# Four buffers in place of two for the weights of the down projection

## The edit

The down weights get four SBUF buffers in turn, in place of two. The two new ones lie in a part of AR2 that the FFN did not use, and their loads count on the semaphores qXT0 and qXT1. The load of chunk ic now waits for the matmuls of chunk ic-4, not ic-2.

```diff
-    wdb = [AR2[:, 24576:25600].bitcast(F16), AR2[:, 25600:26624].bitcast(F16)]
+    wdb = [AR2[:, 24576:25600].bitcast(F16), AR2[:, 25600:26624].bitcast(F16),
+           AR2[:, 28672:29696].bitcast(F16), AR2[:, 29696:30720].bitcast(F16)]
+    wd_sem = ["qWD0", "qWD1", "qXT0", "qXT1"]
...
-            wsl = ic % 2
+            wsl = ic % 4
...
-            if ic >= 2:
-                w.append(("tM", e_wd[ic - 2]))
+            if ic >= 4:
+                w.append(("tM", e_wd[ic - 4]))
             elif k > 0:
-                w.append(("tM", e_wd_prev.get(30 + ic)))
-            ld = b.dma("sync", f"qWD{wsl}",
+                w.append(("tM", e_wd_prev.get(28 + ic)))
+            ld = b.dma("sync", wd_sem[wsl],
                        mk("dma_start", out=wdb[wsl],
                           in_=s_wd2t[ic * 128:(ic + 1) * 128, :]),
                        waits=w)
...
-                    w0 = [(f"qWD{wsl}", ld), (xqT_sem[ts_], ld_t)] + (bw(bank) if ic == 0 else [])
+                    w0 = [(wd_sem[wsl], ld), (xqT_sem[ts_], ld_t)] + (bw(bank) if ic == 0 else [])
```

## What the kernel has to compute

```python
x = x + attn(layernorm(x))           # one head of 1024, windows of 2048 rows
h = layernorm(x)
def bitlinear(x, w):                 # x in 255 levels per row, w in {-1, 0, 1} times a scale
    return einsum('bsi,oi->bso', act_quant(x), weight_quant(w))
gate = silu(bitlinear(h, w_gate))    # 1024 -> 4096
up = bitlinear(h, w_up)              # 1024 -> 4096
x = x + bitlinear(gate * up, w_down) # 4096 -> 1024
```

## Where the time went without the edit

| | before |
|---|---|
| time, median of 2 runs | 3409.93 us |
| profiled execution, its time | 3424.29 us |
| profiled execution, span of the slowest core (core 7) | 3422.7 us |
| spans of the 8 cores | 3371.0 to 3422.7 us |
| mean granted TensorE clock, core 7 | 0.829 |
| busy TensorE / VectorE / ScalarE | 26% / 46% / 8% |
| loads of `s_wd2t` | 128 of 256 KB, 2.9 us from issue to landing |

### One profiled run, no edit

One profiled execution on the slowest core, in us unless ns is written; L12 is line 12 of the kernel. 1 busy time (PEld: TensorE's weight loads), 2 busy tenths in 40 slices (PEclk: granted clock), 3 DMA queues, 4 the chain that ended last, 5 costly groups with the idle time before them and its releaser, 6 DMA issues.

```text
span 3422.7 us, 23222 instructions; the slowest of 8 cores (3371.0 to 3422.7 us)
## 1 busy us (share of the span) xinstructions
PE 886.5 (26%) x3852; PEld 431.3 (13%) x3852; DVE 1587.6 (46%) x3100; ACT 278.5 (8%) x378; POOL 273.1 (8%) x424
## 2 busy tenths in 40 slices
PE   1122120000000000030000000193197188449625
PEld 1122120000000000000000000041042033114202
DVE  4544552333333323323334577746837725744850
ACT  0000000000000000000000000042131122113100
POOL 1111111000000000003333200000000000000000
PEclk9999999999999999955555555596599689769968
DMA  4444454333354333328885411353155354454635
GB/s 119 121 135 129 123 146 153 124 96 97 92 115 112 93 88 92 89 55 185 192 176 132 107 46 37 102 144 81 50 146 128 101 166 125 122 156 128 160 105 154
DMA packets 487118, 404.31 MB, mean 118 GB/s; under 512 B 252481, under 2 KB 424513, under 8 KB 484930
## 3 DMA queue, kind: packets, MB, share of 16 engines
q10 hardware_dynamic: 235008, 176.23, 20.4%
q1 hardware_dynamic: 236034, 163.66, 18.7%
q0 software_dynamic: 15936, 62.93, 5.0%
HBM read 251.67 MB, written 96.47 MB: 102 GB/s over the span
## 4 chain that ended last, share of the span: by engine, by line
DVE 35%; DMA 26%; PE 15%; ACTq 8%; issue 8%; SPq 2%; POOL 2%; DVEq 1%; ACT 1%; POOLq 0%
DVE AR L35 18%; PE pb L35 15%; ACTq L35 8%; DVE p0scr L35 8%; DMA wstg<-w_up 5%; DMA wstg<-w_down 5%; DMA wstg<-w_gate 4%; DVE svec L35 3%; DMA AR<-s_wg 2%; DMA AR<-s_wu 2%; DVE p0f L35 2%; SPq L35 2%; POOL AR L35 2%; DVE qi L35 2%; DVEq L63 1%
## 5 line engine op out<-in xcount | busy, mean ns | idle before, releaser
L35 PE MATMUL pb<-AR 128*128 128x512 bf16 (+1 forms) x3072 | 731.1, 389 | 1140.3 <-DMA AR<-s_wg2t 844.3
L35 PEld LDWEIGHTS pb<-AR 128*128 128x128 bf16 (+1 forms) x3072 | 304.3, 99 | 1567.7 <-issue 1237.4
L35 DVE TENSOR_TENSOR AR<-AR 128x1024 f16<-128x1024 f16 (+2 forms) x464 | 295.5, 637 | 385.6 <-ACT AR L35 273.3
L35 DVE TENSOR_SCALAR p0scr<-wstg,tcols 128x1024 bf16<-128x1024 f32 x192 | 144.5, 753 | 534.3 <-DMA wstg<-w_down 184.7
L35 PE MATMUL pb<-ones_cf,xstage 128*128 128x1 f32 x512 | 113.4, 351 | 410.9 <-DVE xstage L35 410.9
L35 DVE SCALAR_TENSOR_TENSOR p0f<-wstg 128x512 f32<-128x512 f32 x192 | 132.9, 692 | 147.0 <-DMA wstg<-w_gate 45.9
L35 PEld LDWEIGHTS pb<-ones_cf,xstage 128*128 128x128 f32 x512 | 111.6, 330 | 412.6 <-issue 412.6
L35 DVE TENSOR_SCALAR AR<-AR 128x1024 f16<-128x1024 f16 x320 | 136.6, 427 | 35.0 <-DVE AR L35 1.4
L35 DVE TENSOR_REDUCE svec<-AR 128x1 f32<-128x512 f16 (+1 forms) x160 | 126.8, 792 | 28.1 <-DMA AR<-s_x 10.7
L35 ACT ACTIVATE svec<-svec 128x1 f32<-128x1 f32 x32 | 6.5, 203 | 1610.4 <-DVE svec L35 1390.2
L35 PE MATMUL pb<-AR,colsum_cb 128*1 128x512 f16 x32 | 18.2, 621 | 439.9 <-DVE colsum_lo L35 404.3
(11 more groups left out here) (107 smaller groups left out, 731.7 us busy)
## 6 DMA issues: line engine op xcount, KB each, us to landing
wstg<-w_gate ACTq DMA_DIRECT2D x256, 128.0 KB, 2.9
wstg<-w_up ACTq DMA_DIRECT2D x256, 128.0 KB, 2.9
wstg<-w_down ACTq DMA_DIRECT2D x256, 128.0 KB, 2.9
AR<-s_wg2t SPq DMA_DIRECT2D x256, 128.0 KB, 2.9
AR<-s_wu2t SPq DMA_DIRECT2D x256, 128.0 KB, 3.2
AR<-s_wd2t SPq DMA_DIRECT2D x128, 256.0 KB, 2.9
AR<-x_full POOLq DMA_DIRECT2D x64, 256.0 KB, 4.7
AR<-s_x SPq DMA_DIRECT2D x64, 256.0 KB, 4.0
```

The costliest lines, as they stand in the source:

```text
L35: return getattr(E, meth)(*args, **kw)
```

## Forecast, written ahead of the run

The prediction took VectorE to bound the first three down projections and waits for weights to hold up the last. 17.6 us of waits less about 3 gave 3409.9 - 14.5 = about 3395 us, range 3365 to 3425 us.

## Timing with the edit

The edit saved 0.93% of the run time.

| | before | after |
|---|---|---|
| time, median of all executions beside each other | 3422.25 us (42) | 3406.04 us (43) |
| ratio, 95% interval | | 0.9907 (0.9882 to 0.9932) |
| profiled execution, its time | 3424.29 us | 3394.42 us |
| profiled execution, spans of the 8 cores | 3371.0 to 3422.7 us | 3361.2 to 3392.8 us |

The account below looks back on a forecast made before the run.

Parts of the forecast that it names:

- only the last projection is exposed: Down projections: three run under the next block's quantization and gain only idle time; only the last, 86.00 us, can gain.
- the two buffers, and not the transfers or SyncE, set the pace: Last down projection: each load waits for the chunk two before; TensorE waits 17.6 us in 27 waits.
- SyncE's issuing: Last down projection: about 52 us of issuing in 86 us, so four buffers let SyncE run ahead of TensorE's 68 us.
- 17.6 us of waits, less 3 us: Last down projection: weight waits won back, except about 3 us for first chunks and uneven landings; gain 14.5 us.
- TensorE's busy time: Last down projection: TensorE is busy for 67.78 of 86.00 us, and the same matmuls remain after the change.
- The rival on the clock: Last down projection: at clock 0.81 its 256 matmuls take 96 us, kernel about 3420 us; no chance of its own given.
- the transfers had room: Last down projection: DMA share 0.62 would become about 0.78 in 68 us, with the same bytes.

## Review

### Why the prediction was right, and what it sized wrong

**The main cause.** The last of the four down projections is the only one with nothing running beside it. With two weight buffers a load was issued only when the matmuls two chunks back were done, so two chunks cost one round trip: about 2.8 us from issue to landing, 2.05 us of matmuls and a hand-over of about 0.3 us, 5.2 us, or 2.6 us a chunk (2.7 us measured over the whole stage, at a clock of 0.82 in its first 16 us), while the matmuls of a chunk need 2.0 us. With four buffers the loads run ahead and the matmuls nearly alone set the pace: from first to last matmul 86.5 us before, 66.9 us after. With four buffers in that projection alone it took 66.2 us and the kernel 0.9879 of the time before; with four buffers in the three others alone the projection took 86.2 us and the kernel 1.0017.

**That only the last projection is exposed** was right. The first three run under the quantization of the next block, and their evictions stand behind it on VectorE. In the third TensorE's waits for weights fell from 24.7 to 7.3 us and the stage around it stayed at 284 us (284.4 before, 284.3 after).

**That the two buffers, and not the transfers or SyncE, set the pace** was right, and the number of buffers shows it: one gives 203.0 us, two 86.5, three 67.5, four 66.9. The round trip of 5.2 us over three is 1.7 us, under the 2.0 us of a chunk's matmuls, so the fourth buffer finds little left to hide: 0.6 to 1.3 us. What the forecast took as fixed was SyncE's issuing, 52 us in the stage (86.0 less 33.8 us of waiting); with four buffers it is about 62 us of 67.5 (less 5.9 us of waiting), so the room was smaller than forecast, but it was enough.

**The size of the gain** was forecast too small: 14.5 us, and the stage gave 19.6 us. What was mis-sized is the sum "17.6 us of waits, less 3 us", and 3.4 of the 5.1 us that are missing are a term that it put at nothing: TensorE's busy time was taken as fixed at 68 us, but it fell from 67.7 to 64.3 us, with the same 256 matmuls and nearly the same granted clock (0.97 and 0.98). Matmuls overlap, and a run of eight between two pauses takes 2.0 to 2.2 us, where forty in a row took 9.74 us, 1.95 us for eight. Put otherwise, a matmul is recorded with 376 ns and adds 0.24 us in a row, so each pause shows about 0.13 us more of the one ahead of it; 22 pauses fewer (27 before, 5 after) are an estimated 2.9 us. The rest is the waits: the idle time of the stage was 18.8 us in the median core (86.5 less 67.7), of which 2.6 us are left (66.9 less 64.3), so 16.2 us came back and not 14.5. The Trainium skill, Perfetto Trace Analysis, "Identifying the Most-Contended Engine", says that matmul busy share doesn't measure how close TensorE is to its limit, because matmuls are pipelined; the 3.4 us of busy time that went away with the pauses agree.

**The predicted time**, 3395 us, lies 11 us under the measured median of 3406.04 us, inside the range of 3365 to 3425 us. The distance is that of the base: 3409.93 us was the median of two executions, and 42 of them give 3422.25 us. The range is 60 us wide, three times the gain, so that the time falls into it says little of the mechanism; the stage lengths do.

**The ratio** of 0.9907 is 32 us, more than the 19.6 us that the stage gave; 19.6/3422 is a ratio of 0.9943, just above the interval (0.9882 to 0.9932), and the forecast of -0.4% lies above it too. The two measures that use every execution side with the stage: the mean time fell by 19.1 us (0.9944) and the mean span over all cores by 19.9 us, and no other stage from the end of the second block's quantization on changed by more than 0.8 us. The ratio leaves part of the executions out, and more of the longer ones after than before, which accounts for most of the difference. So the change is worth about 20 us, 0.6%, and not 32.

**The rival on the clock** (closed gaps bring the last projection to the pace of the third, at a clock of 0.81, and 256 matmuls at 376 ns take 96 us) was wrong three times. The clock did not fall: 0.98 in the stage. The 0.81 was a mean over 98 us in which TensorE worked, at 0.97, and 55 us in which it stood still, at 0.53. And 376 ns is the recorded length of a matmul that overlaps its neighbours, not its cost; the same median of 376 ns stands in both stages before and after, while a matmul every 0.24 us is what the stage shows. What the clock does cost was seen with one buffer: at a granted clock of 0.60 eight matmuls took mostly 3.57 us, and it fell with longer pauses, not with shorter ones.

**That the transfers had room** was right in its verdict and wrong in its number. The forecast scaled the DMA share with the length of the stage, from 0.62 to 0.78; it became 0.97. The data rate did grow as the stage shrank, from 163 to 210 GB/s, 1.3 times, but the share grew 1.6 times, while the loads landed later (median 4.1 us in place of 2.8). What the share counts that the rate doesn't was not tested. It is no measure of the room that is left either: just ahead of the stage the engines moved 300 GB/s at a share of 1.06.

### What to carry to other kernels

The number of buffers that a stream of loads needs is the round trip (issue to landing, plus the use of the buffer, plus the hand-over) over the time of one use, rounded up: here 5.2 us over 2.0 us is 2.6, so two starve TensorE, three are enough, and the fourth brings 0.6 to 1.3 us. The round trip isn't fixed: with four buffers the landing alone took 4.1 us in the median, so the count is the least that will do. The Trainium skill, Trainium Kernel Development and Optimization, "Best Practices", advises to double-buffer for performance; this stage shows that two is not a number to stop at when a load takes longer than its use. Count only the stages that nothing else covers: the same change was worth 19.6 us in one projection and nothing in three. Where gaps between short runs of matmuls go away, expect a little more than the gaps, here about 0.13 us each. And read a granted clock over the part in which TensorE works, not over a stretch that is partly idle.

### What the runs showed of the hardware

- TensorE's granted clock fell when a pause of about 3 us stood ahead of every chunk: 0.60 over the stage with one buffer, with eight matmuls in 2.68 to 3.57 us. With pauses of about half a microsecond (two buffers) it stayed at 0.97, with eight in about 2.05 us. So a load that is waited for in full cost twice here, 2.9 us of waiting and 1.4 us of slower matmuls a chunk.
- An issue of a 256 KB load on SyncE took 320 ns when SyncE had waited ahead of it, and about 530 ns when it came directly (0.1 us) behind the issue of a transposed load. In the last projection on the slowest core, with two buffers 30 of 32 waited and with four none did; with three, at a DMA share of 0.88, 19 waited and took 320 ns and 13 did not and took 530 ns. So the longer issue goes with its place behind the other one and not with how busy the DMA engines are; what it is spent on isn't shown.
- SyncE's waits for TensorE fell from 33.8 to 5.9 us (11.8 us with three buffers), so in this stage SyncE comes close to being the next limit behind TensorE; how close was not measured by itself.
- TensorE's granted clock read 0.97 while it worked through the third projection with waits of up to 3.6 us between its chunks, and 0.53 in the 55 us after it, in which it had nothing to do.
